# Graph network with a mixture of experts on one core: four changes of order, engine and PSUM bank

## The edit

- In `edges`, ACT copies the own-row columns of block i + 2 at the end of block i (before: of block i + 1 after the first relu of block i); the eviction of the window before follows the second relu (before: the first), the own rows' move to SBUF the third (before: the second). PE multiplies the own rows after the third spread (before: the second).
- In `nodes`, the four stores of a tile are issued by ACT after its copy of the turned rows (before: by SP, after the loads of four tiles later). SP keeps the loads.
- In `project`, ACT converts the source list ahead of the third store of half lists and of the two stores of the target list (before: behind them).
- In `project`, turned rows alternate between two PSUM banks, so PE waits for the copy of two tiles ago (before: of the last tile).

```diff
@@ -203,7 +203,7 @@
         gs = sb(st, "gs", [128, 4, 2 * D])
         p_col = ps(st, "p_col", [128, 7, 512])
         p_one = ps(st, "p_one", [128, 512])
-        p_T, p_g = p_one, p_col[:, 0:4, :]
+        p_T, p_g = (p_one, p_col[:, 4, :]), p_col[:, 0:4, :]
         cols = p_col[:, :, :].rearrange("p b n -> p (b n)")
 
         s_x = [sem(f"a_x{c}") for c in range(3)]
@@ -324,13 +324,13 @@
                           tiles).then_inc(s_recd, 16)
             act.dma_start(hv[2:2 + 2 * RG * 128, :].rearrange("(g r h) n -> r g (h n)", r=128, h=2)[:, :, 0:128],
                           tiles[:, :, 128:256]).then_inc(s_recd, 16)
+            act.wait_ge(s_cols, 1)
+            nc.scalar.copy(ix.src[:, :], cols[:, RG * 128:RG * 128 + NT]).then_inc(s_src, 1)
             act.dma_start(hv[0:2 * RG * 128, :].rearrange("(g r h) n -> r g (h n)", r=128, h=2)[:, :, 128:256],
                           tiles[:, :, 0:128]).then_inc(s_recd, 16)
             for h in range(2):
                 act.dma_start(tabs.dst.rearrange("(g r h e) -> r g h e", r=128, h=2, e=64)[:, :, h, :],
                               recs[:, :, h, 1, :]).then_inc(s_rowd, 16)
-            act.wait_ge(s_cols, 1)
-            nc.scalar.copy(ix.src[:, :], cols[:, RG * 128:RG * 128 + NT]).then_inc(s_src, 1)
             act.wait_ge(s_prep, 3)
             act.dma_start(tabs.key.rearrange("(g r e) -> r g e", r=128, e=128), key[:, :, :]).then_inc(s_rowd, 16)
             act.wait_ge(s_prep, 4)
@@ -349,7 +349,7 @@
                 t = s + 2
                 if 0 <= t < TT:
                     act.wait_ge(s_T, t + 1)
-                    nc.scalar.copy(xT[:, :, t * P:(t + 1) * P], p_T[:, 0:2 * P].rearrange("p (k n) -> p k n", k=2)
+                    nc.scalar.copy(xT[:, :, t * P:(t + 1) * P], p_T[t % 2][:, 0:2 * P].rearrange("p (k n) -> p k n", k=2)
                                    ).then_inc(s_xT, 1)
             act.wait_ge(s_nb, NH)
             act.dma_start(tabs.gather[0:NH * 128, 2 * D:GW].rearrange("(h l) d -> l h d", l=128),
@@ -513,10 +513,10 @@
                 t = s + 2
                 if t < TT:
                     pe.wait_ge(s_norm, t + 1)
-                    if t >= 1:
-                        pe.wait_ge(s_xT, t)
+                    if t >= 2:
+                        pe.wait_ge(s_xT, t - 1)
                     for k in range(2):
-                        last = nc.tensor.transpose(p_T[:, k * P:(k + 1) * P], xn[0:P, t % 2, k * 128:(k + 1) * 128],
+                        last = nc.tensor.transpose(p_T[t % 2][:, k * P:(k + 1) * P], xn[0:P, t % 2, k * 128:(k + 1) * 128],
                                                    ident[0:P, 0:P])
                     last.then_inc(s_T, 1)
 
@@ -1047,16 +1047,17 @@
                     piece(i, c)
                 more = not isinstance(i, int) or i < LASTW
                 relu(i, c)
-                if c == 0 and past(i, 1):
+                if c == 1 and past(i, 1):
                     evict(i - 1, 1 - b, j - 1 + b)
-                if c == 0 and more:
-                    take(i + 1)
-                if c == 1 and more:
+                if c == 2 and more:
                     high(i + 1, 1 - b)
+                if c == 3 and (not isinstance(i, int) or i + 2 <= LASTW):
+                    take(i + 2)
                 if piece and c:
                     piece(i, c)
             take(0)
             high(0, 0)
+            take(1)
             windows(act, step, gather_kv, fold, use_kv)
             evict(LASTW, LASTW % 2, LASTW // 2)
 
@@ -1156,7 +1157,7 @@
                 i = 2 * j + b
                 spread(i, j, b, c)
                 if not isinstance(i, int) or i < LASTW:
-                    if c == 1:
+                    if c == 2:
                         own_rows(i + 1, 1 - b)
                 if c:
                     sums(i, j, b, c - 1)
@@ -1428,17 +1429,8 @@
                         sp.dma_start(hk[r, c:c + 1, :], rows_k[r, bass.ds(s, 1), :]).then_inc(s_ld[c], 16)
                 if isinstance(s, int) and s in (4, 5):
                     ex.load(sp, s - 4, s - 4)
-                t = s - 4
-                if live(t):
-                    sp.wait_ge(s_ln, 4 * t + 4)
-                    for r in SPLIT:
-                        sp.dma_start(rows_n[r, bass.ds(t, 1), :], xr[r, c:c + 1, :, :].rearrange("p o k d -> p o (k d)")
-                                     ).then_inc(s_st[c], 16)
-                        sp.dma_start(rows_o[r, bass.ds(t, 1), :], xr[r, c:c + 1, 1, :]).then_inc(s_st[c], 16)
             sp.dma_start(ex.b1r[:, :], a["L0_ffn_b1"].rearrange("e (f p) -> (e f) p", p=128)).then_inc(ex.s_b1, 16)
-            pipeline(sp, step, TT, 0, TT + 3, 4, 4)
-            for c in range(4):
-                sp.wait_ge(s_st[c], 64 * ((TT - c + 3) // 4))
+            pipeline(sp, step, TT, 0, TT - 1, 4, 4)
 
         @block.gpsimd
         def _(pool):
@@ -1502,7 +1494,8 @@
 
         @block.scalar
         def _(act):
-            def step(s, b):
+            def step(s, c):
+                b, d = c % 2, (c - 1) % 4
                 t = s - 1
                 if live(t):
                     act.wait_ge(s_var, t + 1)
@@ -1524,8 +1517,15 @@
                         act.wait_ge(s_gate, t - 1)
                     nc.scalar.copy(x2T[:, 1 - b, :, :].rearrange("p k n -> p (k n)"), p_xT[:, 1 - b, 0:2 * P]
                                    ).then_inc(s_xTc, 1)
+                    act.wait_ge(s_ln, 4 * t + 4)
+                    for r in SPLIT:
+                        act.dma_start(rows_n[r, bass.ds(t, 1), :], xr[r, d:d + 1, :, :].rearrange("p o k d -> p o (k d)")
+                                      ).then_inc(s_st[d], 16)
+                        act.dma_start(rows_o[r, bass.ds(t, 1), :], xr[r, d:d + 1, 1, :]).then_inc(s_st[d], 16)
             act.wait_ge(s_const, 2)
-            pipeline(act, step, TT, -1, TT, 1)
+            pipeline(act, step, TT, -1, TT, 1, 4)
+            for c in range(4):
+                act.wait_ge(s_st[c], 64 * ((TT - c + 3) // 4))
 
         @block.tensor
         def _(pe):
```

## What the kernel has to compute

```python
def _coo_sum(rows, cols, msg_in, msg_out):
    msg_vect = jax.nn.relu(msg_in[rows] + msg_out[cols])
    return jnp.zeros_like(msg_out).at[rows].add(msg_vect)
...
xn = _layernorm(x, axis=-1)
# gnn: four products of xn, two _coo_sum over the edges, then
#   relu(xn @ Wr + br + concat(msgs_1, msgs_2) @ Wo + bo)
# mix: q, k, v of xn, normed k and v, kv = k^T v / S, (q kv) @ wo + bo
x = x + _L0_gnn_ref(xn, src, dst, ...) + _L0_mix_ref(xn[None], ...)[0]
# ffn: top-1 routing by x @ gate_w into 8 buffers of 977 rows,
#   relu(buf @ w1 + b1) @ w2 + b2, times the gate's probability
x = x + _L0_ffn_ref(_layernorm(x, axis=-1)[None], ...)[0]
```

## Where the time went without the edit

| what | value |
|---|---|
| median of three runs | 3094.05 us (3092.65 to 3098.81) |
| the profiled execution's own time, its span | 3093.71 us, 3092.0 us |
| busy share of the span: PE, DVE, POOL, ACT | 73%, 65%, 58%, 43% |
| gathers of the edge loop on POOL (L746) | 1,616, busy 1532.1 us, mean 948 ns |
| DVE, POOL, PE busy in 1600 to 1800 us (edge loop) | 154.59, 144.47, 140.85 us of 200 |
| PE, DVE, ACT busy in 2400 to 2450 us (node loop) | 37.58, 25.18, 11.80 us of 50 |
| granted TensorE clock, mean | 0.916 of full speed |

### Profiler output for the unedited kernel

How to read it: one execution, slowest core, us unless ns; L and a number is a source line. 1 busy time by engine, 2 the same in 40 slices (tenths; PEclk the granted TensorE clock), 3 DMA queues, 4 the chain that set the end, 5 groups by cost and what they waited for, 6 DMA issues and landing times. The chain is left out here.

```text
span 3092.0 us, 50568 instructions
## 1 busy us (share of the span) xinstructions
PE 2264.2 (73%) x12526; PEld 914.7 (30%) x12526; DVE 2019.1 (65%) x4007; ACT 1323.5 (43%) x2127; POOL 1800.5 (58%) x1921
## 2 busy tenths in 40 slices
PE   2867766677777777666766766777766774999997
PEld 1322211112222222211111111111115563676675
DVE  5778888877787777777777777667654555223222
ACT  1225555555545555445444445555542220333333
POOL 2637777677677777677777777777762332223222
PEclk7989999989889999989989989999988996999999
DMA  7468888777778888788888888888866552123320
GB/s 181 149 190 256 248 254 248 233 239 239 235 237 253 256 254 256 236 249 248 250 248 245 251 248 252 252 263 262 261 202 204 172 179 68 56 64 106 85 56 1
DMA packets 268922, 632.83 MB, mean 205 GB/s; under 512 B 70293, under 2 KB 126102, under 8 KB 268853
## 3 DMA queue, kind: packets, MB, share of 16 engines
q0 software_dynamic: 139360, 500.09, 53.6%
q1 hardware_dynamic: 110881, 126.74, 13.1%
q10 hardware_dynamic: 18612, 5.18, 0.8%
HBM read 559.65 MB, written 78.18 MB: 206 GB/s over the span
## 5 line engine op out<-in xcount | busy, mean ns | idle before, releaser
L746 POOL DMA_INDIRECT gb<-gtab,gidx x1616 | 1532.1, 948 | 621.8 <-issue 457.6
L992 ACT ACTIVATE gb<-gb 128x1024 f32<-128x1024 f32 x808 | 846.5, 1055 | 827.4 <-DVE gb L821 770.9
L821 DVE TENSOR_TENSOR gb<-gb,p_bc 128x1024 f32<-128x1024 f32 x808 | 949.5, 1216 | 349.5 <-PE p_bc L1076 228.8
L1076 PE MATMUL p_bc<-win,hotT 32*128 32x512 f32 x3232 | 475.2, 658 | 358.3 <-DVE gb L821 355.0
L1100 PE MATMUL p_win<-gb,edge_hot 128*32 128x512 f32 x3232 | 477.4, 665 | 3.1 <-ACT gb L992 3.1
L1087 PE MATMUL p_win<-ww,own 128*32 128x512 f32 x1616 | 268.5, 797 | 218.1 <-ACT own L1011 218.1
L1076 PEld LDWEIGHTS p_bc<-win,hotT 32*128 32x128 f32 x3232 | 130.4, 189 | 692.6 <-DVE gb L821 561.5
L830 DVE SCALAR_TENSOR_TENSOR equal<-gb,p_op 128x512 bf16<-128x512 int16 x404 | 274.1, 678 | 0.0
L1808 POOL DMA_INDIRECT out<-y,slot_out x64 | 65.9, 1030 | 342.1 <-DVE y L1895 325.9
L1938 PE MATMUL p_y<-w,hT 128*128 128x256 f32 x1024 | 222.4, 379 | 0.7 <-ACT hT L1826 0.7
L1926 PE MATMUL p_hid<-tokT,w 128*128 128x512 f32 (+1 forms) x512 | 211.1, 573 | 0.9 <-DVE tokT L1864 0.9
(11 more groups left out here) (263 smaller groups left out, 2212.9 us busy)
## 6 DMA issues: line engine op xcount, KB each, us to landing
gb<-gtab,gidx POOLq DMA_INDIRECT x1616
msum<-wres SPq DMA_DIRECT2D x388, 64.0 KB
w<-in_L_ffn_w SPq DMA_DIRECT2D x16, 1024.0 KB, 6.4
rows<-relrows SPq DMA_DIRECT2D x404, 32.0 KB
gtab<-gs SPq DMA_DIRECT2D x50, 224.0 KB
nparts<-msum SPq DMA_DIRECT2D x50, 224.0 KB
ntab<-xr SPq DMA_DIRECT2D x50, 224.0 KB
hktab<-hkst SPq DMA_DIRECT2D x50, 112.0 KB
```

The costliest lines, as they stand in the source:

```text
L746: pool.indirect_dma_start(gb[:, c, s, :], None, tabs.gather, bass.IndirectOffsetOnAxis(gidx[:, b, s, c:c + 1], 0)).then_inc(s_g[c], 16)
L821: V.tensor_tensor(gb[:, c, u, 0:2 * D], gb[:, c, u, 0:2 * D], p_bc[:, u, :], ALU.add).then_inc(s_add, 1)
L992: S.activation(gb[:, c, u, 0:2 * D], gb[:, c, u, 0:2 * D], ACT.Relu).then_inc(s_relu, 1)
L1076: last = T.matmul(p_bc[:, u, :], hotT[strip, b, c * 128:(c + 1) * 128], win[strip, b, :], start=True, stop=True)
```

## Timing with the edit

New time over old: 0.9702, so faster.

The changed kernel takes 3002.24 us (median of four runs, 2999.76 to 3005.68) against 3093.84 us before: the ratio is 0.9702, 95% interval 0.9685 to 0.9719. The profiled executions span 2998.0 us and 3092.0 us, 94.0 us apart, at nearly the same granted TensorE clock (0.917 and 0.916). The forecast of a faster kernel and its range hold; the size of each of the four terms was off, two of them clearly.

The account below looks back on a forecast made before the run. The prediction took POOL's gather queue to set the pace of the edge loop, the long stage. Savings of 50 + 8 + 2 + 13 = 73 us gave 3021 us, range 2988 to 3062.

Parts of the forecast that it names:

- the four terms: Savings forecast: 50 us in the edge loop, 8 at the start, 2 from the second bank, 13 in the node stage.
- the fourth, 2 us: In `project`, the second PSUM bank was to save 2 us, since DVE's five operations fill that loop.
- the gather queue sets the pace: Edge loop: 1,616 gathers on POOL set the pace, each followed by a gap of 0.31 us that waits for nothing.
- the bubble: Edge loop, once a block: PE stands behind own-row columns copied late, then multiplies; DVE waits 4.28 us for the next spread.
- the delay that stays: Edge loop, after the change: the eviction after the second relu still delays the own-row products; no size given.
- about 60 us are lost there and 50 us come back: Edge loop: of POOL's 109.5 us waiting for sums, about 60 us is really lost; 50 us was taken as saved.
- ACT's stores bound the gain at the start: Start: DVE idles 16.77 us, but ACT must issue the same stores before its first square root; 8 us saved.
- the second bank changes little: In `project`, two PSUM banks for turned rows: DVE's five operations fill the loop, so only 2 us saved.
- the node loop goes from SP's eight issues to a loop through ACT: Node stage: a 4.34 us tile becomes about 3.8 to 4.2 us with four transfers on ACT; 13 us over 50 tiles.
- The forecast's way to a slower kernel: Bubble moves to the third quarter, ACT's stores stretch node tiles by 0.6 us: about 3115 us; chance of slower 0.07.

## Looking back

### Why the prediction was right on the mechanisms and off on their sizes

The change made the kernel 91.6 us faster (3093.84 to 3002.24 us); 73 us were forecast. The main cause is in the edge loop: before, PE stood behind own-row columns that ACT copied late in the same block, the quarters behind that were summed late, their gather buffers came free late, and the queue of gathers on POOL, which sets the pace of that loop, ran dry. With the columns copied a block ahead and nothing else changed, the kernel before fell from 3095.02 to 3026.2 us, and the loop's gathers took 2033.5 instead of 2102.3 us. The forecast did not hit by errors that cancel: three of its four terms were too small, and the fourth, 2 us, was 0.9 us too large.

- *That the gather queue sets the pace, and that only its waits can be won.* Right. After the change 1,507 of 1,616 gathers (before: 1,454) wait for nothing that the profile names, and DVE's waits for PE's spread fell from 228.8 to 117.7 us while its waits for a gather to land rose from 115.2 to 149.6 us.
- *That the columns' delay is the bubble.* Right. PE's waits for the columns, 218.1 us in 100 waits, gave way to waits for the eviction, 50.8 us in 98 waits. Moving the products to the third quarter (and the eviction and the move to SBUF with them), with the columns copied as late as before, also removed the wait for them, and took 52.8 us off the kernel: 3042.23 us. The eviction's share, 75.5 us in that kernel, is what the forecast had named as the delay that stays.
- *That about 60 us are lost there and 50 us come back.* Missed by its size: 61.9 us came back. The forecast took the mean of all gaps marked "issue" (no wait that the profile shows), 457.6 / 1454 = 0.31 us, as the queue's own; but the longest of them was 2.1 us. With the columns early alone, none of these gaps was over 0.3 us, and their mean was 449.7 / 1476 = 0.305 us. By that figure some 14 us of the row "issue" were waits too, and the waits for the sums lost 109.5 - 156 x 0.305 = 62 us: 76 us, not 60. By the same count some 12 us of waits are left after the change, for the sums, for DVE and in the row "issue".
- *The later place of the products.* The forecast did not price it apart, and it costs. Early columns alone save 68.8 us in the gathers' stretch, early columns and later products together 61.9 us. Three traces of the loop with both lie between 2039.2 and 2040.4 us, the one trace with early columns alone at 2033.5 us. In that trace PE waits 21.4 us for the eviction ahead of the products, with the whole change 50.8 us. That these waits are the cause of the 7 us was not tried.
- *That ACT's stores bound the gain at the start, 8 us instead of DVE's 16.77 us.* Right in kind. The first square root came 10.5 us earlier (61.40 to 50.90 us), because ACT issues the same stores in either order: it is through with them at 49.57 us (49.41 before), then loads a table for 1.28 us, and DVE waits 7.46 us for it. The trace before had the bound in one row: ACT idled 10.67 us for DVE ahead of that square root. In the three traces with the earlier conversion the first square root comes at 50.6 to 53.3 us, in the three without at 61.4 to 62.8 us; no run took the conversion alone.
- *That the second bank changes little.* Right: around 115 us the loop's transposes come every 1.93 us in both traces, and DVE's five operations, 0.69, 0.15, 0.41, 0.42 and 0.18 us, fill that step. From the first square root to the first gather 1.1 us were saved where 2 us were forecast; the bank was not taken alone.
- *That the node loop goes from SP's eight issues to a loop through ACT of 3.8 to 4.2 us a tile, worth 13 us.* The mechanism was right, the term was too small: the stage took 193.3 instead of 215.7 us, 22.4 us less. SP issued almost without a pause before: it waited under 3 us for anything between 2350 and 2560 us. From square root to square root a tile took 4.23 us on the mean before and 3.76 us after, just under the forecast's 3.8 to 4.2 us. The forecast gave no row for these two bounds; against SP's round of 4.34 us they are worth 7 to 27 us, and the 13 us taken stand for 4.08 us a tile. After the change ACT issues its four stores about 0.49 us apart while DVE and PE already work on the next tile, and the square root follows at once. That ACT's row of issues held the tile back was shown by taking two of the four stores off it: the mean fell to 3.44 us, and the kernel to 2985.87 us.

The forecast's way to a slower kernel, a bubble that only moves to the third quarter and node tiles 0.6 us longer, did not come: in one block near 1600 us PE waits 0.51 us for the eviction there and is through with the products in 1.92 us, while DVE's adds of that quarter run 2.35 us, and the node tiles became 0.46 us shorter.

The Trainium skill, page "DMA: Bandwidth & Descriptors", section "Issuing engines are not separate DMA queues", says that starting transfers from several engines saves only the time that a sequencer needs to start them, and that this time is usually small beside the transfer itself. The first half agrees with the node loop, where the same transfers were issued by two engines and 22.4 us were saved. The second half no trace here can settle, as none has the time to landing of these stores; but small or not beside a transfer, eight issues of 0.53 us each on the mean made up the 4.34 us of SP's round. The Trainium skill, page "Perfetto Trace Analysis", section "DMA Optimizations", says that with loops it may make sense to give inputs to one engine and outputs to another, which is what the change does; here six issues on SP and two on ACT were 16.4 us better than that split by direction.

### What to carry to other kernels

Look for the engine whose queue sets the pace, take the gap that its operations show where nothing holds them, not the mean of all, as its own, and count everything above it as what can be won. Where an engine with an in-order program waits for a small operand, copy that operand an iteration ahead before moving the larger work; moving both can be worse than moving one. Transfers are work for the engine that issues them: add up the issues on each engine in a loop, and move only as many as it takes until neither engine's row of issues holds the other engines back. Judge a loop by the mean of its passes: one tile of 3.58 us beside one of 4.34 us promises 38 us in 50 tiles, and the stage gave 22.4 us.

### What the runs showed of the hardware that was not expected

With the columns early alone, the mean granted TensorE clock over the span was 0.883 to 0.892 of full speed in four runs, against 0.91 to 0.919 in the seven runs of the kernel before, and yet that kernel's gathers ran the shortest of all variants, 2033.5 us from first to last. PE was busy for 314 of 400 us there (800 to 1200 us) and for 301 of 400 us in the changed kernel at the higher clock, 0.93 against 0.89 in that stretch: PE became busier, and the loop, whose pace POOL sets, was still the shortest. Why the clock was lower there was not tried.
